# A state-space scan and the expert layer behind it: an earlier gate product, the output projection in groups, and loads ahead of semaphore clearing

### Which function is being tuned?

```python
def step(h, inp):                                  # 256 time steps, 16 images
    dt_t, B_t, C_t, x_t = inp
    h = jnp.exp(dt_t[..., None] * A) * h + (dt_t * x_t)[..., None] * B_t[:, None, :]
    return (h, jnp.einsum('bdn,bn->bd', h, C_t))
_, ys = jax.lax.scan(step, h0, scan_xs)
y = (ys.transpose(1, 0, 2) + xc * D) * jax.nn.silu(z)
out = _layernorm(_clamp(y @ out_proj_w.T), 1, 0)   # eps 1e-5
x = x + _clamp(out)
t = tokens(x); t = t + experts_L1(_ln_t(t))        # top 2 of 8, capacity 640
x = x + mixer_L2(_ln_c(x)); t = t + experts_L2(_ln_t(t))
```

### What does the change do?

The gate product moves from step 4 of the next chunk to step 2, adding up follows three steps behind where a spread is now one step ahead of it (the order of the two in the middle of a chunk stays), TensorE's loop over chunks is written out, and D times x is made in quarters. The stages of the output projection and its norm go away. Their work is done group by group inside the second layer's expert stage, with the normalising on ScalarE. In every expert stage the gate weights' load, and in the third layer's also the loads of results, now stand ahead of the clearing of semaphores.

```diff
-    EVERY, DEEP, LAG = 4, 4, 4
+    EVERY, DEEP, LAG, FINISH = 4, 4, 3, 2
...
+                def spreads(c, n):
+                    if n == 0:
+                        spread(c, 0)
+                    if n < NS - 1:
+                        spread(c, n + 1)
...
                         for h in range(HALVES):
-                            pe.matmul(y_ps[h], skip_w[:, h, :], m.xc[:, h, chunk(c)], start=True, stop=False)
+                            for q in range(2):
+                                i, o = q * Q, (q ^ h) * Q
+                                pe.matmul(y_ps[h][o:o + Q, :], skip_w[i:i + Q, h, :], m.xc[i:i + Q, h, chunk(c)],
+                                          start=True, stop=False)
...
-                with pe.Fori(1, NB) as c:
+                for c in range(NB):
                     for n in range(NS):
-                        spread(c, n)
+                        spreads(c, n)
                         if n >= LAG:
-                            add_up(c, n - LAG, False)
-                        else:
-                            add_up(c - 1, n + NS - LAG, False)
+                            add_up(c, n - LAG)
+                        elif c:
+                            add_up(c - 1, n + NS - LAG)
...
-                        if n == LAG and c is not first:
+                        if n == FINISH and c is not first:
                             finish(c - 1, c * NS)
...
-        state_space_output(nc, core, m)
-        layer_norm(nc, core, "lnso", core.xn_tm, core.xn_tm, None, core.eps5, clip_first=True, add_clipped=True)
...
-                zero_last(core, sp)
+                sp.dma_start(gate_w[:, :], w["gate_wT"]).then_inc(s["gate_in"], 16)
                 if add_before:
                     for g in range(GROUPS):
                         js = slice(g * GJ, (g + 1) * GJ)
                         for k in range(2):
                             sp.dma_start(back[k][:, js, :], results_before[:, k, js, :]).then_inc(b_in[g], 16)
-                sp.dma_start(gate_w[:, :], w["gate_wT"]).then_inc(s["gate_in"], 16)
+                zero_last(core, sp)
...
+                def scan_products(g):
+                    if g:
+                        pe.wait_ge(s["taken"], g)
+                    for j in range(GJ):
+                        at = slice((g * GJ + j) * P, (g * GJ + j + 1) * P)
+                        for h in range(HALVES):
+                            last = pe.matmul(prod_ps(j // 4)[:, j % 4 * P:(j % 4 + 1) * P], scanned.gate[:, h, at],
+                                             scanned.out_w[:, h, :], start=h == 0, stop=h == HALVES - 1)
+                        if j % 4 == 3:
+                            last.then_inc(s["prod"], 1)
...
+                def take_scanned(g):                       # VectorE: clip out of PSUM
+                    for n in range(2):
+                        dve.wait_ge(s["prod"], 2 * g + n + 1)
+                        at = slice((2 * g + n) * BANK, (2 * g + n + 1) * BANK)
+                        taken = dve.tensor_scalar(xn_rows[:, at], prod_ps(n), -10.0, 10.0, ALU.max, ALU.min)
+                    chain(taken)
+                    dve.sem_inc(s["taken"], 1)
+                def add_scanned(g):
+                    at = slice(2 * g * BANK, 2 * (g + 1) * BANK)
+                    dve.wait_ge(s["normed_m"], (g + 1) * GJ)
+                    chain(dve.tensor_scalar(xn_rows[:, at], xn_rows[:, at], -10.0, 10.0, ALU.max, ALU.min))
+                    chain(dve.tensor_tensor(core.x_rows[:, at], core.x_rows[:, at], xn_rows[:, at], ALU.add))
...
+                if mixed == "scanned":                     # VectorE's order
+                    take_scanned(0); mixed_moments(0); take_scanned(1); mixed_moments(1)
+                    add_scanned(0); moments(0); normalise(0); add_scanned(1); moments(1)
+                    scores(0); take_scanned(2); route(0); normalise(1); mixed_moments(2)
+                    scores(1); take_scanned(3); route(1); add_scanned(2); moments(2)
+                    normalise(2); mixed_moments(3); scores(2); route(2); add_scanned(3)
+                    moments(3); normalise(3); scores(3); route(3)
```

More of the change, by code:

```diff
@@ L776, in state_space_scan @@
         b_row = buf("b", [P, BANK])
-        skip_w = buf("skip_w", [P, HALVES, P])
+        skip_w = buf("skip_w", [P, HALVES, Q])
         c_in = [s[f"c_in{q}"] for q in range(DEEP)]
@@ L836, in spread @@
                     d = dve_step(c, n)
-                    if c is not first or n >= 2:
-                        wait_turn(pe, s["input"], d - 1, core.passed)
+                    if d >= 2:
+                        pe.wait_ge(s["input"], d - 1)
                     pe.matmul(b_bc[(n - n // EVERY) % 2], m.pick[:, n, :], m.bs[:, chunk(c)], start=True, stop=True)\
                         .then_inc(s["b_bc"], 1)
+                def spreads(c, n):
[3 more added lines that the diff above has]
+                        spread(c, n + 1)
                 def quarters(rows, stop):
@@ L849, in quarters, with add_up @@
                     return last
-                def add_up(c, n, constant):
+                def add_up(c, n):
                     if n == 0:
-                        if not constant:
-                            wait_turn(pe, s["y_read"], c * 3, core.passed)
+                        if c:
+                            pe.wait_ge(s["y_read"], c * 3)
                         for h in range(HALVES):
-                            pe.matmul(y_ps[h], skip_w[:, h, :], m.xc[:, h, chunk(c)], start=True, stop=False)
-                    if constant:
-                        pe.wait_ge(s["hc"], c * NS + n + 1)
-                    else:
-                        wait_turn(pe, s["hc"], c * NS + n + 1, core.passed)
-                    quarters(hc[n % 2], n == NS - 1).then_inc(s["summed"], 1)
[L864 to L869, removed]
-                with pe.Fori(1, NB) as c:
+                            for q in range(2):
+                                i, o = q * Q, (q ^ h) * Q
+                                pe.matmul(y_ps[h][o:o + Q, :], skip_w[i:i + Q, h, :], m.xc[i:i + Q, h, chunk(c)],
+                                          start=True, stop=False)
+                    pe.wait_ge(s["hc"], c * NS + n + 1)
+                    quarters(hc[n % 2], n == NS - 1).then_inc(s["summed"], 1)
+                pe.wait_ge(s["skip"], 2 * HALVES)
+                for c in range(NB):
                     for n in range(NS):
-                        spread(c, n)
+                        spreads(c, n)
                         if n >= LAG:
-                            add_up(c, n - LAG, False)
-                        else:
-                            add_up(c - 1, n + NS - LAG, False)
+                            add_up(c, n - LAG)
+                        elif c:
+                            add_up(c - 1, n + NS - LAG)
                 for n in range(NS - LAG, NS):
-                    add_up(NB - 1, n, True)
+                    add_up(NB - 1, n)
             @block.scalar
@@ L891, in _ @@
                 first = 0
[L892 to L897, removed]
+                for h in range(HALVES):
+                    for r in (0, Q):
+                        act.activation(skip_w[r:r + Q, h, :], core.ident[r:r + Q, r:r + Q], ACT.Copy, scale=m.d[r:r + Q, h:h + 1])\
+                            .then_inc(s["skip"], 1)
                 act.wait_ge(s["cleared"], 2)
@@ L990, in _, with state_space @@
                 pool.wait_ge(s["hc"], NB * NS)
[L993 to L998, removed]
-                zero_last(core, sp)
[L1001 to L1017, removed]
+def state_space(nc, core, w, m):
     with ExitStack() as ctx:
@@ L1021, in buf @@
             return ctx.enter_context(nc.sbuf_tensor(f"ss_{label}", shape, dt))
-        m = MixerBuffers()
-        m.xc, m.gate = buf("xc", [P, HALVES, T]), buf("gate", [P, HALVES, T])
+        m.xc = buf("xc", [P, HALVES, T])
         m.bs = buf("bs", [3 * NS, T], BF16)
         m.pick = buf("pick", [3 * NS, NS, P], BF16)
-        m.a, m.d, m.out_w = buf("a", [P, HALVES, NS]), buf("d", [P, HALVES]), buf("out_w", [P, HALVES, C])
+        m.a, m.d = buf("a", [P, HALVES, NS]), buf("d", [P, HALVES])
         m.dt_room = buf("dt_room", [P, HALVES * B * (LEAD + HW)])
@@ L1124, in experts @@
 def experts(nc, core, layer, w, act_fn, score, n_tiles, capacity=None, bias=True, shared=None,
-            meanwhile=None, add_before=False, add_after=True):
+            meanwhile=None, mixed=None, scanned=None, add_after=True):
+    add_before = mixed == "grouped"
     had = dict(core.pool_count)
@@ L1133, in experts @@
                "b_in0", "b_in1", "b_in2", "b_in3", "sh_in", "sh_h", "sh_act", "sh_y", "sh_sum",
-               "stats_m", "var_m", "std_m", "scaled", "normed_m", "turned_m", "cm_m", "prod", "prod_added",
+               "stats_m", "var_m", "std_m", "scaled", "normed_m", "turned_m", "cm_m", "prod", "prod_added", "taken",
```

(101 more changed lines are left out.)

### What does the profiler show before the change?

The page is one execution under the profiler, slowest core; times in us unless marked ns, Lnnn a source line. Parts: engine busy times, 40 slices in busy tenths (PEclk is TensorE's granted clock), DMA queues, the critical chain, the costliest instruction groups (busy, mean ns, idle before and its releaser), DMA issues. The chain is left out here.

```text
span 2146.2 us, 34326 instructions
## 1 busy us (share of the span) xinstructions
PE 1376.2 (64%) x8904; PEld 1006.1 (47%) x8905; DVE 1249.2 (58%) x2741; ACT 761.7 (35%) x1755; POOL 947.0 (44%) x795
## 2 busy tenths in 40 slices
PE   4489631996185555565666234936299916999993
PEld 2369631996131111111113223935289813899993
DVE  4489860333967988888886961338323377422334
ACT  2189520442155433333332111423133313553441
POOL 1010055554010788787785074524735500552551
PEclk7589755998585676766668556965599956999996
DMA  4600212223101433344331211242122132120224
GB/s 153 286 2 1 89 39 60 64 64 89 25 9 17 98 94 87 88 98 90 87 92 50 92 46 33 68 112 87 52 66 68 48 80 111 39 60 29 67 68 118
DMA packets 131459, 157.13 MB, mean 73 GB/s; under 512 B 19658, under 2 KB 96047, under 8 KB 130784
## 3 DMA queue, kind: packets, MB, share of 16 engines
q1 hardware_dynamic: 113968, 125.57, 21.0%
q0 software_dynamic: 17408, 30.60, 4.4%
HBM read 101.30 MB, written 59.64 MB: 75 GB/s over the span
## 5 line engine op out<-in xcount | busy, mean ns | idle before, releaser
L1842 POOL DMA_INDIRECT results<-ex_y,ex_x x288 | 291.5, 1012 | 324.5 <-DVE ex_y L1804 207.8
L1835 POOL DMA_INDIRECT slots<-ex_row,ex_idx x256 | 254.1, 992 | 216.7 <-DVE ex_idx L1653 112.8
L1567 ACT ACTIVATE ex_hid<-ps,ex_w_all 128x256 f32<-128x256 f32 x416 | 174.2, 470 | 320.3 <-PE ps L1430 319.3
L1441 PEld LDWEIGHTS ps<-ex_w_all,ex_hid 128*128 128x128 f32 x2304 | 278.6, 192 | 6.4
L1441 PE MATMUL ps<-ex_w_all,ex_hid 128*128 x2304 | 280.6, 275 | 0.0
L1430 PE MATMUL ps<-ex_xT,ex_w 128*128 128x256 f32 x1152 | 278.6, 386 | 0.8 <-DVE ex_xT L1790 0.8
L847 PE MATMUL ps<-xn_cm,ident 64*64 64x512 f32 x1024 | 204.0, 878 | 110.7 <-POOL xn_cm L977 110.0
L888 ACT ACTIVATE ps<-ss_dt_room,ss_a 128x510 f32 (+1 forms) x256 | 166.0, 680 | 278.0 <-DVE xn_cm L928 196.0
L1430 PEld LDWEIGHTS ps<-ex_xT,ex_w 128*128 128x128 f32 x1152 | 212.4, 195 | 24.4 <-DVE ex_xT L1790 1.0
L977 POOL TENSOR_TENSOR xn_cm<-xn_cm,xn_tm 128x1024 f32<-128x1024 f32 x64 | 150.4, 2350 | 120.0 <-DMA xn_tm<-bc 111.3
L977 POOL TENSOR_TENSOR xn_cm<-scan_h,xn_tm 128x1024 f32<-128x1024 f32 x64 | 149.8, 2354 | 66.4 <-PE ps L847 66.4
(11 more groups left out here) (387 smaller groups left out, 2224.6 us busy)
## 6 DMA issues: line engine op xcount, KB each, us to landing
xn_tm<-bc SPq DMA_DIRECT2D x128, 256.0 KB, 3.9
ex_x<-slots SPq DMA_DIRECT2D x152, 129.0 KB, 2.2
slots<-fill SPq DMA_DIRECT2D x18, 924.5 KB, 14.3
ex_row<-results SPq DMA_DIRECT2D x32, 512.0 KB, 7.2
ex_w_all<-in_L_experts SPq DMA_DIRECT2D x24, 578.0 KB, 8.2
scan_b<-bc SPq DMA_DIRECT2D x32, 256.0 KB, 3.6
results<-ex_y,ex_x POOLq DMA_INDIRECT x288, 2.3
results<-fill SPq DMA_DIRECT2D x4, 1024.0 KB, 26.2
```

The lines of the kernel that those rows point to most:

```text
L1441: last = pe.matmul(y_ps[u % 2][:, t, :], hid[u % 2][:, f, t * P:(t + 1) * P], of(e, at, at + C), start=f == 0, stop=f == FT - 1)
L1567: act.activation(hid[u % 2][:, f, :], h_ps[u % 2][:, f, :], act_fn, bias=of(e, B1 + f, B1 + f + 1) if bias else 0.0).then_inc(s["act"], 1)
L1835: pool.indirect_dma_start(core.slots, bass.IndirectOffsetOnAxis(ap=idx[:, k, j:j + 1], axis=0), row[k][:, j, :], None, bounds_check=ROWS - ...
L1842: pool.indirect_dma_start(core.results, bass.IndirectOffsetOnAxis(ap=xbuf[v][:, t, C:C + 1].bitcast(I32), axis=0), ybuf[v][:, t, :], None, ...
```

### What were the times without the change?

| what | value |
|---|---|
| median of 3 runs (lowest to highest) | 2147.69 us (2147.02 to 2149.49) |
| the profiled execution: its own time, its span | 2147.99 us, 2146.2 us |
| busy: TensorE, VectorE, ScalarE, GpSimd | 64%, 58%, 35%, 44% |
| granted TensorE clock, mean over the span | 0.755 of full speed |
| first and last scan (L928), start | 707.8 us, 1150.7 us |
| GpSimd's weighing (L977), x128 | 300.2 us busy, about 2.35 us each |
| VectorE's scans (L928), x128 | 2.28 us each |

### Did it help?

New time over old: 0.9682, so faster.

The changed kernel takes 2079.2 us (median of 4 runs, 2077.54 to 2083.82) against 2148.09 us before (4 runs, 2147.02 to 2149.49): 0.9682 of the time, 95% interval 0.9666 to 0.9699, 68.9 us less. The profiled execution took 2077.54 us, with a span of 2075.8 us.

The account below looks back on a forecast made before the run. VectorE was taken to bound the scan, GpSimd's 64 gapless scatters the routing once begun, and VectorE's wait for results to count in the third layer; 42 + 24 + 4 = 70 us took 2147.7 to 2078 us, range 2066 to 2090.

Parts of the forecast that it names:

- The scan: In the scan, VectorE's wait in each of seven chunks should vanish with the gate product two steps sooner: 42 us.
- The way to slower: TensorE's written-out scan code late by 10 us in each of eight chunks, other gains lost: about 2185 us; slower, chance 0.02.
- One part of that step: In the scan, TensorE makes the smaller D times x, one sum and the spread during VectorE's some 6 us of work.
- The first scatter: Routing after the scan: scatters start some 45 us after its end, from 35.3 plus about 10 us; 25 us sooner.
- The step that was mis-sized: Routing's later groups: each costs VectorE about what its 16 scatters cost GpSimd, so about 1 us is lost again.
- The third layer: Third layer's stage: VectorE's 9.60 us wait for results, loads issued about 4 us late; this goes, counted as 4 us.

### Why was the prediction right, and where a term was off?

**What set the time.** Of the 68.9 us, about 41 come from moving the gate product from step 4 to step 2 of the next chunk. Before, VectorE stood idle behind it for 6.0 us on average in each of seven chunks until TensorE had made D times x, one sum and one spread; now it has 5.5 us of its own work to do meanwhile. That one number alone, put into the kernel before, took it from 2149.16 to 2106.85 us, and its scan stretch from 456.75 to 416.51 us; put back in the changed kernel it cost 32.4 us (2111.59 us) and brought back 29.8 us of VectorE's waits in seven chunks. The cost is less than 42 us there because D times x in quarters is 1.8 us shorter in each open chain. The other gain, about 26 us by the traces, is in the routing behind the scan and in the third layer's loads; these two were not run by themselves.

**The scan: 42 us forecast, 41.0 us measured.** The prediction read one wait in each of seven chunks, 42.2 us in all, and forecast that it would vanish behind some 6 us of VectorE's own work. It did: VectorE no longer waits there, and GpSimd, which still waits 2.2 us for each chunk's first sum, keeps up. The way to slower that the prediction named, TensorE's written-out code coming late by 10 us at each chunk, did not come: with the gate product early the scan stretch took 416.51 us with the loop as it was and 415.79 us with the written-out one.

**One part of that step was not needed.** The prediction let TensorE make a smaller D times x in that time. With D times x put back to full products in the changed kernel it took 2078.55 us, no longer than with quarters (2079.2 us). TensorE's chain behind the gate product (D times x, one sum, one spread) is then 5.1 to 5.5 us long instead of 4.0 and still ends about when VectorE asks, 5.5 us after the gate product. That it fits is partly luck: estimates made ahead of the runs counted 0.4 to 0.9 us of wait per chunk for the full products and missed, because they took the sum behind them at 1.98 us, its time at half clock, and it ran in 1.09 to 1.46 us.

By the Trainium skill, "TensorE: Matmul & The Clock Gate", Part 1, a monitor grants the array half or full clock by how busy it has lately been. The traces agree in direction: in the seven chunks the sum was granted 0.50 to 0.60 behind the quarters and 0.73 to 1.00 behind the longer full products. What decides it in a single chunk is not shown: in the kernel before, behind the same full products and some 9 to 10 us of idle time ahead of them, it was granted anything from 0.50 to 1.00.

**The first scatter: 45 us after the scan forecast, 43.3 us measured.** The prediction took 35.3 us from the grouped stage that the third layer already had and added about 10 us for what is new. The 35.3 us do not begin at that stage's first VectorE row, as the prediction has it, but where VectorE begins to add the results; from the first row it is 45.1 us. The term held all the same: here 5.9 us pass until VectorE takes the first products and 37.4 us from there to the first scatter. From the scan's end to the first scatter the trace before has 70.1 us, so 26.8 us were won where 25 were counted.

**The step that was mis-sized: the later groups keep up but for 1 us.** They lost 5.1 us (89.79 us from first scatter to first tile load, 84.69 before). The prediction set VectorE's work for a group equal to its 16 scatters, 20.6 us on GpSimd. VectorE was busy for less, 13.9, 17.3 and 14.6 us between the first scatters of successive groups, but these came 22.1, 24.0 and 21.2 us apart. What was left out is that VectorE now waits inside a group, 4.7 us in the second group's routing for TensorE's projections, and in the two groups after it 4.6 us for the gates' products and 3.6 us for ScalarE's exponentials, of which the scatters of the group before hide only a part. With the projections of groups 2 and 3 issued sooner, the idle time ahead of groups 1 to 3 beyond the usual 0.30 us fell from 5.2 to 2.7 us, so they were about half of it; the kernel took 2078.08 us, no gain that can be told from the noise. What sets the other half stays open.

**The third layer: 4 us forecast, 4.2 us measured.** The loads of results are issued as the stage begins and not 3.5 us later, VectorE's wait for them fell from 9.60 to 5.79 us, and its first scatter comes 40.6 us after VectorE's first row of the stage instead of 45.1.

**The sum.** 42 + 24 + 4 = 70 us gave 2078 us; the traces show 41.0 + 21.7 + 4.2 = 66.8 us in these stretches. Another 3.6 us of the span lie in stretches for which nothing was forecast (2.05 us ahead of the scan, 0.98 us in the tiles, 0.55 us behind). By these 3.6 us the profiled execution's 70.4 us came to meet the forecast, which is luck; the medians differ by 68.9 us.

### What carries over to other kernels?

When an in-order engine stands between two uses of one buffer, ask which instruction of the waiting engine could sooner release it: moving the release here gave about 41 of 68.9 us, while shortening the work behind it gave nothing once it was hidden. Before pipelining a stage by groups, count not only each engine's work per group but the waits between engines inside a group, since the engine that used to be far ahead is then just in time. Compare the length of the chain at the clock it will have, not at the one in the row.

### What did the runs show of the hardware that was not expected?

Shorter work on TensorE slowed the work behind it. D times x took 1.98 us in 64-row quarters instead of 3.78 us, but TensorE was then granted 0.51 for the sum behind it, which took 1.93 us and not 1.09: at this chunk 0.84 of the 1.80 us came back, and 0.5 to 0.8 us over the seven chunks. Over the whole scan of the changed kernel the granted clock was 0.65 with the quarters and 0.71 with full products put back, and TensorE was busy for 268.1 us with the quarters, more than the 264.6 us with the full products. The kernel's time was the same, since VectorE set it.

By the Trainium skill, "TensorEngine Tiling (Array Packing)", Key Properties, 64x64 tiles of the array can work in parallel. The rows agree: eight matmuls of 64 by 64, each 1.08 us long, took 1.98 us together, where four full ones of 1.06 us, started one after the other, took 3.78 us; both ran at a granted clock of 0.50.
